# Routing and the last expert in a four-layer kernel: choices, row turns and combinations reordered

**Profile.** One profiled execution on the slowest core, in us unless ns is written; L12 is line 12 of the kernel. 1 busy time (PEld: TensorE's weight loads), 2 busy tenths in 40 slices (PEclk: granted clock), 3 DMA queues, 4 the chain that ended last, 5 costly groups with the idle time before them and its releaser, 6 DMA issues. The chain is left out here.

```text
span 1150.3 us, 10888 instructions
## 1 busy us (share of the span) xinstructions
PE 1039.8 (90%) x3888; PEld 608.3 (53%) x3888; DVE 481.7 (42%) x980; ACT 297.6 (26%) x607; POOL 240.9 (21%) x280
## 2 busy tenths in 40 slices
PE   7799899999979999999979999997987449898998
PEld 3444444644367777777534444443333348675775
DVE  5585855556122222221054333114677826772001
ACT  2315233610001111111102111114843522442000
POOL 2212111003700000000037746422475320000000
PEclk9899999999989999999989999998988569998999
DMA  9700000302577776674243202000066834222440
GB/s 354 286 1 0 1 1 0 133 24 83 199 235 228 224 212 214 214 220 154 76 144 110 74 12 62 0 1 10 20 140 146 261 120 147 85 99 74 146 147 19
DMA packets 52854, 134.45 MB, mean 117 GB/s; under 512 B 5265, under 2 KB 21905, under 8 KB 49985
## 3 DMA queue, kind: packets, MB, share of 16 engines
q1 hardware_dynamic: 42640, 106.95, 29.7%
q0 software_dynamic: 5664, 18.35, 4.7%
q10 hardware_dynamic: 4496, 8.46, 1.9%
HBM read 95.73 MB, written 38.29 MB: 117 GB/s over the span
## 5 line engine op out<-in xcount | busy, mean ns | idle before, releaser
L746 PE MATMUL ps<-arena 128*128 128x256 f32 x640 | 142.5, 382 | 9.1 <-DVE arena L1205 9.1
L746 PEld LDWEIGHTS ps<-arena 128*128 128x128 f32 x640 | 122.4, 192 | 33.0 <-issue 16.8
L2151 PE MATMUL ps<-arena,xnt 128*128 128x256 f32 x448 | 101.6, 386 | 4.0 <-DVE arena L2298 2.8
L2151 PEld LDWEIGHTS ps<-arena,xnt 128*128 128x128 f32 x448 | 86.1, 194 | 19.4 <-issue 5.8
L1262 POOL DMA_INDIRECT arena<-expert_out,small x32 | 34.2, 1069 | 270.6 <-DMA expert_out<-arena 261.6
L1144 PE MATMUL ps<-arena 128*128 128x512 f32 (+1 forms) x192 | 86.7, 600 | 0.0
L1750 PE MATMUL ps<-arena 128*128 128x512 f32 x128 | 65.7, 658 | 12.3 <-DVE rows L1794 9.8
L1218 DVE TENSOR_TENSOR arena<-ps,arena 128x256 f32<-128x256 f32 x32 | 13.6, 425 | 138.3 <-ACT arena L1171 138.3
L746 PE MATMUL ps<-xnt,arena 128*128 128x512 f32 x160 | 69.7, 592 | 0.0
L463 PE MATMUL ps<-arena,xnt 128*128 128x512 f32 x128 | 58.3, 600 | 2.1 <-DVE arena L662 1.9
L455 PE MATMUL ps<-arena 128*128 128x512 f32 x128 | 57.3, 595 | 1.0 <-ACT arena L384 1.0
(11 more groups left out here) (326 smaller groups left out, 1528.0 us busy)
## 6 DMA issues: line engine op xcount, KB each, us to landing
xnt<-in_chunks_dram SPq DMA_DIRECT2D x48, 512.0 KB, 3.4
arena<-in_w_expert_dram SPq DMA_DIRECT2D x16, 1408.0 KB, 6.2
arena<-in_w_expert_dram SPq DMA_DIRECT2D x16, 768.0 KB, 5.3
rows_kept<-rows SPq DMA_DIRECT2D x4, 2052.0 KB, 12.5
expert_in<-arena SPq DMA_DIRECT2D x1, 8192.0 KB, 34.0
arena<-expert_in SPq DMA_DIRECT2D x64, 128.0 KB, 6.4
expert_out<-arena ACTq DMA_DIRECT2D x16, 512.0 KB, 6.6
out_dram<-arena SPq DMA_DIRECT2D x16, 256.0 KB, 2.0
```

The costliest lines, as they stand in the source:

```text
L746: mm = pe.matmul(out, w[:, j, lo:lo + P], x[:, j, :], start=(j == 0), stop=(j == KT - 1))
L2151: mm = pe.matmul(bank((what, i))[:, hh * SEL:(hh + 1) * SEL], chunk(what, i)[:, j, hh * P:(hh + 1) * P], ht[:, j, :], start=(j == 0), stop ...
```

**Starting point.**

| what | value |
|---|---|
| time, median of 3 runs | 1155.62 us |
| the profiled execution's own time | 1152.21 us |
| its span | 1150.3 us |
| mean granted TensorE clock (share of full) | 0.954 |
| TensorE matmul, busy | 1039.8 us (90%) |
| VectorE, busy | 481.7 us (42%) |
| ScalarE, busy | 297.6 us (26%) |
| GpSimd, busy | 240.9 us (21%) |
| DMA, mean | 117 GB/s |

**Task.**

```python
x = x + _L0_attn_ref(_layernorm(x), ...)
x = x + _L0_ffn_ref(_layernorm(x), ...)      # experts
x = x + _L1_attn_ref(_layernorm(x), ...)
x = x + _L1_ffn_ref(_layernorm(x), ...)

def _L0_ffn_ref(...):                        # E = 16, K = 2, D = 512, I = 352, CAP = 256
    scores = jnp.sqrt(jax.nn.softplus(logits))
    _, idx = jax.lax.top_k(scores + gate_b, K)
    w = jnp.take_along_axis(scores, idx, axis=1)
    w = w / jnp.sum(w, axis=1, keepdims=True)
    e = idx.reshape(-1)
    onehot = jax.nn.one_hot(e, E, dtype=jnp.int32)
    pos = jnp.sum(onehot * (jnp.cumsum(onehot, axis=0) - 1), axis=1)
    valid = pos < CAP
    ...
    buf = jnp.zeros((E, CAP, D), xt.dtype).at[e, posc].add(x_pairs)
    g = jnp.einsum('ecd,eid->eci', buf, W1)
    u = jnp.einsum('ecd,eid->eci', buf, W3)
    out = jnp.einsum('eci,edi->ecd', jax.nn.silu(g) * u, W2)
    y_pairs = out[e, posc] * (w.reshape(-1) * valid)[:, None]
    y = y_pairs.reshape(T, K, D).sum(axis=1)
    shared = (jax.nn.silu(xt @ Ws1.T) * (xt @ Ws3.T)) @ Ws2.T
    return y + shared
```

**Modification.** In the routing block both choices are made one behind the other, ahead of the first block's additions; the counting matmul moves up, between the gate and the up product of the second row block's first part; the second choice's addresses come one activation earlier; and the first two experts' rows are turned at that block's end. In the experts block the first two experts no longer wait for a turn, the last expert's down products come ahead of all three parts of the last shared row block, and the four combinations are put behind its first and second activation, two each.

```diff
--- before.py
+++ after.py
@@ -768,6 +768,11 @@
         sp.dma_start(k.xe[e % 2][g * SUB:(g + 1) * SUB, :, :], rows[g]).then_inc(done, 16)
 
 
+def turn_expert(k, dve, e):
+    return dve.transpose(k.xet[e % 2].rearrange("p j (b i) -> p b j i", i=SUB),
+                         k.xe[e % 2].rearrange("p b (j d) -> p b j d", d=SUB))
+
+
 def load_expert(k, sp, e, part, done):
     lo, hi = (0, W_UP) if part == "up" else (W_UP, W_ALL)
     sp.dma_start(k.w_expert[e % 2][:, lo:hi], k.io["w_expert"][e][:, lo:hi]).then_inc(done, 16)
@@ -794,9 +799,10 @@
     return [(what, n, m) for m in range(FM) for what in "gu"], [("down", n, i) for i in range(BT)]
 
 
-def shared_up(k, pe, inner, n, m):
+def shared_up(k, pe, inner, n, m, parts="gu"):
     up, _ = weights(k.w_shared)
-    for h, what in enumerate("gu"):
+    for what in parts:
+        h = "gu".index(what)
         inner.free(pe, (what, n, m))
         b = k.ps[:, inner.bank((what, n, m)), :]
         up_product(pe, b, b[:, 0:BW // 2], up, k.x2nt[n], m, h, BW).then_inc(inner.filled, 1)
@@ -915,13 +921,15 @@
             pe.wait_ge(k.s_shared, 16)
             for n in range(NB - 1):
                 for m_ in range(FM):
-                    if (n, m_) == (1, 2):
-
+                    if (n, m_) == (1, 0):
+                        shared_up(k, pe, inner, n, m_, "g")
                         pe.wait_ge(s["chosen"], 1)
                         outer.free(pe, ("before",))
                         b = ps[:, outer.bank(("before",)), :]
                         pe.matmul(b[:, 0:E_], c(k, "before"), m, start=True, stop=True)
                         pe.matmul(b[:, E_:2 * E_], c(k, "ones"), m, start=True, stop=True).then_inc(outer.filled, 1)
+                        shared_up(k, pe, inner, n, m_, "u")
+                        continue
                     shared_up(k, pe, inner, n, m_)
                 if n == 0:
 
@@ -1041,16 +1049,14 @@
             done(dve.tensor_tensor(te(biased), te(score), per_expert(gate_b), ALU.add))
             hidden(0, 2)
             choose(0, first)
+            choose(1, second)
+            dve.tensor_tensor(m, first, second, ALU.add).then_inc(s["chosen"], 1)
             for i in range(BT):
                 add_shared(0, i)
-            hidden(1, 0)
-            choose(1, second)
-            dve.tensor_tensor(m, first, second, ALU.add).then_inc(s["chosen"], 1)
             done(dve.tensor_tensor(total, k.weight[0], k.weight[1], ALU.add))
             done(dve.reciprocal(total, total))
             for slot in range(2):
                 done(dve.tensor_tensor(k.weight[slot], k.weight[slot], total, ALU.mult))
-            hidden(1, 1)
             outer.full(dve, ("before",))
             b = ps[:, outer.bank(("before",)), :]
             within, whole = b[:, 0:E_], b[:, E_:2 * E_]
@@ -1061,8 +1067,10 @@
                               ALU.add).then_inc(outer.empty(("before",)), 1)
             dve.wait_ge(outer.empty(("before",)), outer.at[("before",)] // 4 + 1)
             give(0, first)
+            hidden(1, 0)
+            give(1, second)
+            hidden(1, 1)
             hidden(1, 2)
-            give(1, second)
             for i in range(BT):
                 add_shared(1, i)
             for n in range(2, NB - 1):
@@ -1070,6 +1078,9 @@
                     hidden(n, m_)
                 for i in range(BT):
                     add_shared(n, i)
+            for e in range(2):
+                dve.wait_ge(k.xe_in[e], 16 * (P // SUB))
+                turn_expert(k, dve, e)
 
 
 def experts(k):
@@ -1094,7 +1105,8 @@
             sp.dma_start(k.xnt[:, 0:3 * KT * D], io["w_attention"][:, 0:3 * KT * D]).then_inc(k.attention_in, 16)
             for e in range(NE):
                 if e + 2 < NE:
-                    sp.wait_ge(s["xt_out"], e + 1)
+                    if e >= 2:
+                        sp.wait_ge(s["xt_out"], e - 1)
                     load_rows(k, sp, e + 2, k.xe_in[e % 2])
                     sp.wait_ge(s["gu_full"], FM * (e + 1))
                     load_expert(k, sp, e + 2, "up", k.up_in[e % 2])
@@ -1122,7 +1134,8 @@
                 p = e % 2
                 w, _ = weights(k.w_expert[p])
                 pe.wait_ge(k.up_in[p], 16 * (e // 2 + 1))
-                pe.wait_ge(s["xt_out"], e + 1)
+                if e >= 2:
+                    pe.wait_ge(s["xt_out"], e - 1)
                 for m in range(FM):
                     if e >= 2:
                         pe.wait_ge(s["h_out"], FM * (e - 2) + m + 1)
@@ -1149,9 +1162,8 @@
             for e in range(1, NE):
                 up(e)
                 down(e - 1)
-            shared_up(k, pe, inner, last_block, 0)
             down(NE - 1)
-            for m in range(1, FM):
+            for m in range(FM):
                 shared_up(k, pe, inner, last_block, m)
 
             pe.wait_ge(s["y_used"], ST * NE)
@@ -1200,13 +1212,9 @@
             def turn(e):
                 p = e % 2
                 dve.wait_ge(k.xe_in[p], 16 * quarters * (e // 2 + 1))
-                if e >= 2:
-                    dve.wait_ge(s["gu_full"], FM * (e - 1))
-                dve.transpose(k.xet[p].rearrange("p j (b i) -> p b j i", i=SUB),
-                              k.xe[p].rearrange("p b (j d) -> p b j d", d=SUB)).then_inc(s["xt_out"], 1)
-
-            turn(0)
-            turn(1)
+                dve.wait_ge(s["gu_full"], FM * (e - 1))
+                turn_expert(k, dve, e).then_inc(s["xt_out"], 1)
+
             for e in range(NE):
                 p = e % 2
                 for m in range(FM):
@@ -1228,8 +1236,8 @@
                     turn(e + 2)
             for m in range(FM):
                 shared_hidden(k, dve, inner, last_block, m, shared, m)
-                if m:
-                    for i in range(2 * (m - 1), 2 * m):
+                if m < FM - 1:
+                    for i in range(2 * m, 2 * m + 2):
                         combine(k, dve, i)
             normalise(k, dve, 0)
             for i in range(BT):
```

**Estimate beforehand.** The prediction took TensorE, busy for 90% of the span, as the bound, so its stalls at block edges are paid in full. Gains of 5.2 and 1.4 us sum to 6.6 off 1155.6: 1149.0 us, range 1144 to 1154.

**Effect.** Run time stayed within half a per cent, down by 0.34%.

The changed kernel takes 1147.73 us (median of 20 runs, 1142.40 to 1151.59) against 1151.32 us for the kernel before, run beside it (20 runs, 1148.23 to 1158.43). The ratio is 0.9966 with a 95% interval of 0.9950 to 0.9981: 0.34% faster, 3.9 us of 1151.3.

A forecast was written before the change was run, and what follows sets the result against it.

The forecast's parts named there:

- The first edge: From routing to the experts: scatters start about 10 us earlier, TensorE starts near 318.5 instead of 323.7, worth about 5 us.
- The second edge: Before the last shared down products: TensorE resumes at 590.6 instead of 591.99, worth 1.4 us; quicker landing up to 4.
- the first term: Gain from routing to the experts, where the first expert's products wait for turned rows: about 5 us, 5.2 in the sum.
- the class that had 0.39: Whole kernel's time within 0.5% of the kernel before, given chance 0.39.

The follow-up runs named there:

- the end part alone: Kernel before, with only the last expert's down products put first and two combinations behind each of the first two activations; 1157.04 us, ratio 1.0008.
- the routing part alone: Changed kernel with the experts block's end put back; choices first, scatters early and first turns in the routing block stay; 1153.28 us, ratio 0.9964 to kernel before.

**Why the prediction was right in direction and in range, and its sum too large.**

**The main cause.** The change is 0.34% faster because the rows are scattered to the experts about 10 us earlier, so TensorE's wait at the edge from routing to the experts fell from 9.09 to 4.55 us. The loads of the first experts' rows, which follow the scatters, were the last to arrive at that edge before (issued until 320.80 us, VectorE done at 315.5); now they are issued until 307.06 and VectorE, with its additions until 311.8 and two turns behind them, is the last. That is why 10 us of lead gave 4.5 us. With the routing part of the change alone the ratio is 0.9964 (0.9947 to 0.9980), against 0.9966 for the whole; with the part at the end of the experts block alone it is 1.0008 (0.9987 to 1.0029).

**The first edge: mechanism right, size nearly.** Forecast: scatters 10 us earlier, rows landed when VectorE has added its last sums, about 5 us gained. Measured: scatters 10.25 us earlier, no idling of VectorE ahead of the turns, 4.54 us off the stage (101.54 to 97.00). Most of the part missing is the edge itself. VectorE ended both turns at 314.07 us (311.71 and 2.36), and TensorE's first expert matmul came at 315.62, 1.55 later; the forecast put the turns' end at 317.89 on the old trace (315.52 and 2.37) and TensorE's start at 318.5, and so left 0.6 us for it. The forecast also wrote 323.7 for TensorE's start before, where the trace has 323.88; by the trace it forecast 5.4 us. Putting the turns ahead of the edge is no gain in itself: with the earlier scatters kept and both turns put back behind the edge, TensorE's wait was 3.69 us, because it then needs only the first turn after the edge.

**The second edge: the wait right, the gain too large as far as it can be seen.** This is TensorE's wait ahead of the last shared down products. Forecast: 1.4 us, because four combinations stand ahead of VectorE's last activation (its product of the shared expert's last part, which those products need) and the first gather still takes 8.5 us. The wait did fall by 1.30 us, from 5.20 to 3.90, with the gather at 8.46. The step that the runs do not bear out is taking the whole of the shorter wait as time gained. The 20 matmuls behind it still ran in part at the lower clock, and took 12.11 us where they had taken 11.15, so that of the 1.30 us 0.34 was left in these executions. The next rows are windows over that stretch, one for each of four kernels (columns: stretch, its length, then busy us of TensorE, of its weight loads, VectorE, ScalarE and GpSimd, the granted clock, DMA share, GB/s). The kernel before:

```profile
591.99:603.14 11.15, 11.15 (x20) 4.61 (x20) 8.46 (x15) 0.00 (x0) 1.24 (x2) 0.79 0.00 0
```

The changed kernel:

```profile
583.05:595.16 12.11, 12.11 (x20) 4.94 (x20) 3.99 (x7) 0.00 (x0) 0.00 (x0) 0.73 0.00 0
```

The changed kernel with the old order of combinations:

```profile
581.82:590.68 8.86, 8.86 (x20) 3.70 (x20) 6.98 (x13) 0.00 (x0) 1.24 (x2) 1.00 0.00 0
```

The changed kernel with the turns behind the edge:

```profile
583.09:593.65 10.56, 10.55 (x20) 4.28 (x20) 3.99 (x7) 0.00 (x0) 0.00 (x0) 0.84 0.00 0
```

1.00 is all of it at 2.4 GHz; 0.73 and 0.84 are mixes with 1.2 GHz. A wait of 3.90 us gave 12.11 and one of 3.84 gave 10.56, so an execution can lose or keep more here than the 1.30 us of wait that was saved. The stage from the first expert to the next layer came out at 280.77 us against 280.46, and at 280.38 with the end part alone, and the time with the end part alone shows no gain (ratio 1.0008). A small one is not ruled out: wait and products together took 16.35 and 16.67 us with the old end of the block (the kernel before, the routing part alone), and 16.01, 15.86 and 14.40 with the new one (the changed kernel, the end part alone, the turns put back), one execution each. The interval of the time allows up to 1.5 us, so it does not exclude the forecast 1.4. The Trainium skill ("TensorE: Matmul & The Clock Gate", section "What's actually happening") says of a kernel's start that how many matmuls run slow differs between runs of one kernel. The two windows with the same code in this stretch agree, in the middle of the kernel: 12.11 and 10.56 us behind waits of 3.90 and 3.84; they are of two kernels, and how far two executions of one kernel differ there no run shows.

**Where the earlier gathers' lead went.** The last expert's products, its store and the gathers did come about one shared group earlier, as forecast: the first gather was issued 9.8 us before TensorE's wait began (577.00 and 586.79 us), and 16.7 us in the changed kernel (562.49 and 579.15). VectorE idled 5.16 us until that gather had landed and then made four combinations, in place of two, ahead of the activation that TensorE waits for: ScalarE had its input ready at 578.04 us, VectorE began it at 581.42. With the earlier gathers kept and VectorE's old order (two combinations ahead of the last activation, two behind it), TensorE's wait was 0.62 us, the 20 matmuls took 8.86 us at clock 1.00, and the ratio was 0.9930 (0.9905 to 0.9955). So the end could have given about 5 us in that stage (280.46 to 275.08: 4.6 of wait and 2.3 of slow clock, less 1.3 at the next edge), and the order of the combinations took it. The Trainium skill ("PSUM — Partial Sum Buffer", section "Engine vs sequencer instructions") calls VectorE's queue a strict first-in, first-out one; the 3.38 us between 578.04 and 581.42 agree: VectorE was busy with the last two combinations while the activation's input lay ready.

**The sum.** Forecast 6.6 us (5.2 and 1.4); measured 3.9 (2.2 to 5.8 by the interval). 4.5 of the first term's 5.2 stood; of the second's 1.4 no run shows a gain in the time, and 0.3 was left in the profiled execution. The forecast 1149.0 us took 1155.62 as the base, where the kernel before measured 1151.32 over 20 runs and the changed one 1147.73: so part of the closeness of the two times is luck with the base. From 1151.3 the same sum would have given 1144.7, 3.0 us below the measured time.

**The chance.** Faster by over 0.5% had the larger chance, 0.57, and did not come. It hung on both terms holding: 0.5% is 5.8 us, and the first term alone was forecast at 5.2 and measured at 4.5. The measured 0.34% is in the class that had 0.39.

**What to carry to other kernels.**

When a transfer is made to land earlier, look at the in-order queue that uses it: work put ahead of the instruction that the bottleneck waits for can spend most of the lead (here 5.6 of 6.9 us), and the same work put behind it cost 1.3 us at the next edge. A wait of the bottleneck that is shortened but not closed may give back less than it saves where the clock falls in it (here 0.3 of 1.3 us in one execution, with no gain to be seen in the time); closing it gave the wait and the clock. At an edge between blocks, put ahead of it only what must be there: the edge is paid from the last engine to arrive, and moving two turns ahead of it cost 0.86 us of wait here.

**What the runs showed of the hardware that was not expected.**

- The edge from routing to the experts takes 1.5 to 1.6 us from the last engine's end to the first instruction behind it: 1.55 us with the turns ahead of it, and 1.56 us of idling of VectorE with the turns behind it. Not every edge costs that: from the experts to the next layer it is 0.47 us (VectorE's end at 592.74 to TensorE's start at 593.21, with the old order of combinations). At the first of the two the kernel clears its semaphores between two barriers of all engines (`recycle`), at the second it does not; no run takes that out, so the reason is not shown.
- The slow clock's cost does not follow the length of the wait between 3.7 and 9.1 us. The 20 down products took 11.15 and 11.50 us behind 5.20 and 5.17 us, 12.11, 12.03 and 10.56 behind 3.90, 3.83 and 3.84, and 8.86 behind 0.62. The first expert's 40 products took 10.40 and 10.80 behind 9.09 us, 11.02 and 10.56 behind 4.55, and 11.35 behind 3.69.
